# The second expert layer computed turned, and turned back by TensorE one tile later

### What does this kernel compute?

```python
def ffn(x, Wg, bg, W1, b1, W2, b2):            # x: 4096 rows of 128, E=8 experts, H=512, K=2
    topk_scores, topk_idx = jax.lax.top_k(x @ Wg.T + bg, 2)
    topk_probs = jax.nn.softmax(topk_scores, axis=-1)
    combine = jnp.sum(topk_probs[..., None] * jax.nn.one_hot(topk_idx, 8), axis=-2)
    for e in range(8):
        h = jax.nn.relu(x @ W1[e].T + b1[e])
        y = h @ W2[e].T + b2[e]
        out = out + combine[..., e:e + 1] * y
    return out

x = x + gnn(layernorm(x), adj, ...)            # a 4096 x 4096 masked, tanh'ed adjacency times features
x = x + ffn(layernorm(x), ...)
```

### What was edited?

The second layer's operands change sides: the weights are held and the hidden values are streamed, 256 columns at a time, so the result has the features on the partitions (13 matmuls in place of 26, over the same number of columns). VectorE copies it out of the bank (`yt_out`), TensorE turns it back in two float32 transposes after the next tile's first layer (`turn_y`), and ScalarE scales the tile that was turned, one tile later than before. `yt` lies in a free part of `abuf`.

```diff
--- before.py
+++ after.py
@@ -100,6 +100,7 @@
 
         a_flat = abuf[:, :, :, :].rearrange("p a b c -> p (a b c)")
         xld = a_flat[:, 0:NX * 2 * ROW].rearrange("p (n s w) -> p n s w", n=NX, s=2)
+        yt = a_flat[:, 5120:5120 + 2 * TS].rearrange("p (q s) -> p q s", q=2)
         ysb = a_flat[:, 2560:2560 + NX * TS].rearrange("p (n s d) -> p n s d", n=NX, s=2)
         yin = t_flat.rearrange("p (g k c d) -> p g k c d", g=NK, k=2, d=D)
         t_half = t_flat[:, 5632:8192].bitcast(fp16)
@@ -316,6 +317,8 @@
         s_h = sem("s_h")
         s_relu = sem("s_relu")
         s_hs = sem("s_hs")
+        s_yt = sem("s_yt")
+        s_ytc = sem("s_ytc")
         s_y = sem("s_y")
         s_yo = sem("s_yo")
         s_sc = [sem(f"s_sc{i}") for i in range(NX)]
@@ -975,15 +978,23 @@
                                              0.0, hh[:, q, hb, :].rearrange("p h s -> p (h s)"),
                                              ALU.max, ALU.subtract).then_inc(s_hs, 1)
 
+            def yt_out(t, q):
+                dve.wait_ge(s_yt, t + 1)
+                dve.tensor_copy(yt[:, q, :], bank[6 + q][:, 0:TS]).then_inc(s_ytc, 1)
+
             copy_x(0, 0, fresh=True)
             copy_x(1, 1, fresh=True)
             for t in range(F0):
                 cut_h(t, t % 2)
+                if t:
+                    yt_out(t - 1, (t - 1) % 2)
                 copy_x(t + 2, t % 2)
             with dve.Fori(0, (NT - F0) // 2) as g:
                 for j in range(2):
                     cut_h(g * 2 + F0 + j, (F0 + j) % 2)
+                    yt_out(g * 2 + F0 + j - 1, (F0 + j - 1) % 2)
                     copy_x(g * 2 + F0 + 2 + j, (F0 + j) % 2)
+            yt_out(NT - 1, (NT - 1) % 2)
 
 
             for g in range(NK):
@@ -1116,7 +1127,7 @@
 
             def relu_h(t, q, fresh=False):
                 if not fresh:
-                    act.wait_ge(s_y, t - 1)
+                    act.wait_ge(s_yt, t - 1)
                 for half in range(2):
                     act.wait_ge(s_h, t * 2 + half + 1)
                     act.activation(hh[:, q, half * 2:half * 2 + 2, :].rearrange("p h s -> p (h s)"),
@@ -1125,20 +1136,21 @@
             def y_out(t, u, q):
                 act.wait_ge(s_y, t + 1)
                 for s in range(2):
-                    last = act.activation(ysb[:, u, s, :], bank[6 + q][:, s * D:(s + 1) * D], ACT.Copy,
+                    last = act.activation(ysb[:, u, s, :], bank[6 + q][:, TS + s * D:TS + (s + 1) * D], ACT.Copy,
                                           scale=xld[:, u, s, D + 1:D + 2])
                 last.then_inc(s_yo, 1)
 
             for t in range(F0):
                 relu_h(t, t % 2, fresh=t < 2)
-                if t:
-                    y_out(t - 1, (t - 1) % NX, (t - 1) % 2)
+                if t > 1:
+                    y_out(t - 2, (t - 2) % NX, (t - 2) % 2)
             with act.Fori(0, NG) as g:
                 for j in range(NX):
                     t = F0 + j
                     relu_h(g * NX + t, t % 2)
-                    y_out(g * NX + t - 1, (t - 1) % NX, (t - 1) % 2)
-            y_out(NT - 1, (NT - 1) % NX, (NT - 1) % 2)
+                    y_out(g * NX + t - 2, (t - 2) % NX, (t - 2) % 2)
+            for t in range(NT - 2, NT):
+                y_out(t, t % NX, t % 2)
 
 
             for g in range(NK):
@@ -1375,23 +1387,27 @@
                         last.then_inc(s_h, 1)
 
             def layer2(t, q, e, fresh=False):
+
                 if not fresh:
                     pe.wait_ge(s_yo, t - 1)
-                for s in range(2):
-                    pe.matmul(bank[6 + q][:, s * D:(s + 1) * D], ones_h[:, :],
-                              b2_hl[:, bass.ds(e, 1), :].rearrange("p o d -> p (o d)"),
-                              start=(s == 0), stop=False, skip_group_check=True)
+                dst = bank[6 + q][:, 0:TS]
+                pe.matmul(dst, b2_hl[:, bass.ds(e, 1), :].rearrange("p o d -> p (o d)"),
+                          ones_h[:, :].rearrange("p (o s) -> p o s", o=1).to_broadcast([P, 2, P]),
+                          start=True, stop=False)
                 for hb in range(HB):
                     if hb % 2 == 0:
                         pe.wait_ge(s_hs, t * 2 + hb // 2 + 1)
                     hi = w2h[:, bass.ds(e, 1), hb, :].rearrange("p o d -> p (o d)")
                     lo = w2l[:, bass.ds(e, 1), hb, :].rearrange("p o d -> p (o d)")
-                    for s in range(2):
-                        dst = bank[6 + q][:, s * D:(s + 1) * D]
-                        hs, ls = hh[:, q, hb, s * P:(s + 1) * P], hl[:, q, hb, s * P:(s + 1) * P]
-                        pe.matmul(dst, hs, hi, start=False, stop=False, skip_group_check=True)
-                        pe.matmul(dst, hs, lo, start=False, stop=False, skip_group_check=True)
-                        last = pe.matmul(dst, ls, hi, start=False, stop=(hb == HB - 1), skip_group_check=True)
+                    pe.matmul(dst, hi, hh[:, q, hb, :], start=False, stop=False)
+                    pe.matmul(dst, hi, hl[:, q, hb, :], start=False, stop=False)
+                    last = pe.matmul(dst, lo, hh[:, q, hb, :], start=False, stop=(hb == HB - 1))
+                last.then_inc(s_yt, 1)
+
+            def turn_y(t, q):
+                pe.wait_ge(s_ytc, t + 1)
+                for s in range(2):
+                    last = pe.transpose(bank[6 + q][:, TS + s * D:TS + (s + 1) * D], yt[:, q, s * P:(s + 1) * P], ident[:, :])
                 last.then_inc(s_y, 1)
 
             for t in range(2):
@@ -1406,6 +1422,8 @@
                 pe.wait_ge(s_xl[(t + 2) % NX], ((t + 2) // NX + 1) * 16)
                 turn_x(t + 2, (t + 2) % NX, t % 2)
                 layer1(t + 1, (t + 1) % 2, experts[k + 1], fresh=t < 1)
+                if t:
+                    turn_y(t - 1, (t - 1) % 2)
                 layer2(t, t % 2, experts[k], fresh=t < 2)
             with pe.Fori(0, NG) as g:
                 experts = load_experts(nc, pe, g * NX + F0, NX + 1)
@@ -1414,7 +1432,9 @@
                     pe.wait_ge(s_xl[(t + 2) % NX], g * 16 + ((t + 2) // NX + 1) * 16)
                     turn_x(g * NX + t + 2, (t + 2) % NX, t % 2)
                     layer1(g * NX + t + 1, (t + 1) % 2, experts[j + 1])
+                    turn_y(g * NX + t - 1, (t - 1) % 2)
                     layer2(g * NX + t, t % 2, experts[j])
+            turn_y(NT - 1, (NT - 1) % 2)
 
 
 # ---- launch: one core; the host only lays the arrays out ----
```

### What did one profiled run look like?

How to read it: one execution, slowest core, us unless ns; L and a number is a source line. 1 busy time by engine, 2 the same in 40 slices (tenths; PEclk the granted TensorE clock), 3 DMA queues, 4 the chain that set the end, 5 groups by cost and what they waited for, 6 DMA issues and landing times.

```text
span 541.6 us, 9010 instructions
## 1 busy us (share of the span) xinstructions
PE 416.3 (77%) x2671; PEld 260.2 (48%) x2672; DVE 357.1 (66%) x835; ACT 339.6 (63%) x345; POOL 252.9 (47%) x421
## 2 busy tenths in 40 slices
PE   0899988997986899998394898220999898989800
PEld 0455433443432455444151443210799797989700
DVE  5984299977997995787393795742455455555435
ACT  2799977799967977999386794000456455555400
POOL 2079511006007718547548837752166646464600
PEclk9999999999899999999898898655799989898955
DMA  8577299876555764884465570113333223232078
GB/s 259 218 262 282 97 354 331 290 258 229 196 197 228 232 255 187 276 308 176 162 247 181 187 250 10 50 42 111 80 85 91 82 56 88 59 91 61 25 205 260
DMA packets 44695, 95.55 MB, mean 176 GB/s; under 512 B 5684, under 2 KB 32744, under 8 KB 36464
## 3 DMA queue, kind: packets, MB, share of 16 engines
q1 hardware_dynamic: 33472, 80.06, 43.2%
q0 software_dynamic: 6048, 12.72, 7.1%
q10 hardware_dynamic: 5136, 2.30, 1.5%
HBM read 83.28 MB, written 12.67 MB: 177 GB/s over the span
## 4 chain that ended last, share of the span: by engine, by line
PE 23%; issue 8%; DVE 7%; POOL 5%; SPq 4%; DMA 3%; ACT 0%; POOLq 0%; DVEq 0%
PE bank L1371 3%; PE bank L1372 3%; PE bank L1373 3%; PE bank L1394 3%; PE bank L1392 3%; PE bank L1393 3%; PE bank L1261 2%; SPq L455 2%; POOL routed_rows L564 2%; DVE marks L812 2%; POOL expert_rows L594 2%; PE bank L1359 2%; DMA tbuf<-expert_rows 1%; DVE nrm L736 1%; PE bank L1381 1%
## 5 line engine op out<-in xcount | busy, mean ns | idle before, releaser
L1261 PE MATMUL bank<-tbuf,g_sb 128*128 128x512 f32 x512 | 235.9, 609 | 4.8 <-ACT tbuf L1012 3.2
L1261 PEld LDWEIGHTS bank<-tbuf,g_sb 128*128 128x128 f32 x512 | 95.9, 195 | 115.3 <-issue 104.9
L812 DVE SCALAR_TENSOR_TENSOR marks<-abuf,marks 128x2048 bf16<-128x2048 int32 x56 | 128.2, 2289 | 1.1
L1008 ACT ACTIVATE tbuf<-abuf 128x2048 f32<-128x2048 f32 x64 | 121.4, 1898 | 10.1 <-DMA abuf<-in_adj_tiles 3.9
L1012 ACT ACTIVATE tbuf<-tbuf 128x2048 f32<-128x2048 f32 x64 | 122.3, 1910 | 2.0
L594 POOL DMA_INDIRECT expert_rows<-abuf x78 | 76.7, 983 | 69.6 <-ACT abuf L1128 40.7
L564 POOL DMA_INDIRECT routed_rows<-aug,slots x64 | 86.3, 1348 | 35.2 <-issue 19.9
L1122 ACT ACTIVATE tbuf<-bank 128x512 f16<-128x512 f32 x78 | 46.5, 597 | 46.1 <-PE bank L1373 44.8
L974 DVE SCALAR_TENSOR_TENSOR tbuf<-bank,tbuf 128x512 f16<-128x512 f32 x78 | 51.9, 690 | 35.1 <-ACT tbuf L1122 35.1
L1392 PE MATMUL bank<-w2h,tbuf 128*128 x312 | 57.0, 225 | 0.0
L1393 PE MATMUL bank<-w2l,tbuf 128*128 x312 | 56.9, 225 | 0.0
(11 more groups left out here) (222 smaller groups left out, 563.2 us busy)
## 6 DMA issues: line engine op xcount, KB each, us to landing
abuf<-in_adj_tiles SPq DMA_DIRECT2D x64, 1024.0 KB, 5.3
abuf<-routed_rows SPq DMA_DIRECT2D x41, 130.0 KB, 2.3
wstage<-in_w POOLq DMA_DIRECT2D x16, 256.0 KB, 4.5
tbuf<-expert_rows SPq DMA_DIRECT2D x16, 256.0 KB, 5.5
out<-xres ACTq DMA_DIRECT2D x8, 256.0 KB, 5.1
expert_rows<-abuf POOLq DMA_INDIRECT x78, 2.3
routed_rows<-pad SPq DMA_DIRECT2D x9, 130.0 KB, 3.0
routed_rows<-aug,slots POOLq DMA_INDIRECT x64, 3.8
```

The costliest lines, as they stand in the source:

```text
L812: dve.scalar_tensor_tensor(mark, bits_in, 1.0, mark, ALU.min, ALU.add).then_inc(s_raw, 1)
L1008: act.activation(tbuf[:, n % NBUF, :, :], abuf[:, n % NBUF, :, :], ACT.Square).then_inc(s_sq, 1)
L1261: last = pe.matmul(ps_feat[ib % 2][:, :], g_sb[:, c, :], tbuf[:, buf, cc, :], start=(c == 0), stop=(c == C - 1))
```

### How fast was the old version?

| | |
|---|---|
| median of 3 runs | 541.36 us (539.7 to 542.06) |
| the profiled execution: its time, its span | 543.33 us, 541.6 us |
| PE busy | 416.3 us (77%) |
| DVE, ACT, POOL busy | 357.1, 339.6, 252.9 us |

### What did the forecast say?

TensorE was taken to bound the stage of the experts: 39 tiles x (0.27 - 0.03) = 9.4 us, plus 0.5 us for half-clock tiles and about 1 us at the end, together 11 us, so 552 us (547 to 556, 8 chances in 10).

### Did it help?

The kernel now needs 1.0% more time.

The changed kernel takes 546.58 us (545.0 to 548.18, 11 runs) against 540.84 us (538.54 to 544.35, 11 runs) before: ratio 1.0102, 95% interval 1.0075 to 1.013, so 4.1 to 7.0 us slower and 5.5 us by the ratio. The profiled execution took 547.88 us, its span 546.1 us.

A forecast was written before the change was run, and what follows sets the result against it.

The forecast's parts named there:

- That wide matmuls save next to nothing a tile: Second layer on TensorE: 13 matmuls of 256 columns take 1.42 us against 1.45 us for 26, saving 0.03 us a tile.
- The price of a turn: Two float32 transposes added on TensorE: 0.12 us each, with something for the change of type 0.27 us a tile.
- That the copy on VectorE is hidden: VectorE's copy after the second layer takes 0.42 us; its transposes come more than 1.3 us later, so it is hidden.
- The loop boundaries: TensorE's idle at three loop boundaries, 1.71 us in one window, and reduced clock behind; no change in the sum.
- the way in which the time could end on the other side: Shorter instruction stream removes all three boundary pauses and reduced clocks: 8 us back, about 544 us; 0.05 within 0.5%, 0.03 faster.
- That tiles at the half clock add 0.5 us: Stage of the experts: some four tiles run near the half clock, which adds about 0.5 us.
- The tail: End of the experts' stage: the last tile is copied, turned and scaled in a row before its stores, about 1 us more.

### Why the prediction had the direction right and twice the size

The forecast was 552 us, 11 us more than before; measured were 546.6 us, 5.5 us more by the ratio (4.1 to 7.0).

**The main cause of the slowdown is the turning back on TensorE**, which has no idle time in the steady part of this stage. The two float32 transposes hold it for 0.22 us a tile, and the wide matmuls give 0.03 us back: a tile takes 3.17 us instead of 2.985, 39 x 0.187 = 7.3 us. Runs with each half alone bear this out. With only the transposes added to the old kernel it became 8.9 us slower (7.2 to 10.6), against 39 x 0.22 = 8.6. With only the second layer turned and no turning back the kernel became 4.7 us faster than before (3.1 to 6.3).

**That wide matmuls save next to nothing a tile: right.** Thirteen of 256 columns take 1.42 us, 26 of 128 took 1.45. The start of one narrow matmul follows the last by 1.45 / 26 = 55.8 ns, that of a wide one by 109 ns. The Trainium skill (TensorE: Matmul & The Clock Gate, "Wait — 56ns, not 53.3ns?") has the columns at 2.4 GHz plus a fixed 2.5 ns or so for each matmul. The trace agrees: estimated from that page they are 53.3 + 2.5 = 55.8 ns and 106.7 + 2.5 = 109.2 ns.

**The price of a turn: the first mis-sized term.** The prediction took 0.27 us a tile for the two transposes, 0.24 from four of them in the first stage and the rest for the change of type. The change of type costs nothing that shows, and the pair took 0.22 us. The net 0.187 us a tile, instead of 0.24, makes 39 x 0.053 = 2.1 us less than forecast.

**That the copy on VectorE is hidden: right.** It takes 0.42 us and is over 0.9 us before the transposes that need it, in a tile read from the steady part. In the whole profile TensorE waited for it at two places, 1.3 us together, one of them at the very end.

**The loop boundaries: the step that failed.** The sum left them as they were, and spoke of them only as the way in which the time could end on the other side, with all three gone. They did change, by part of that:

- The idle stretches at the three boundaries shrank from 1.82, 1.87 and 1.88 us to 1.43, 1.60 and 1.63 us: 0.9 us.
- Behind such a stretch TensorE's granted clock can fall from 2.4 to 1.2 GHz for a while, which costs 1.6 us. Three profiles of the kernel before show 3, 1 and 1 falls behind three boundaries, five thirds of a fall on average. The changed kernel shows none in either of its two profiles, which chance alone would hardly give (at five falls in nine, six boundaries without one come about once in a hundred times). That is 5/3 x 1.6 = 2.7 us given back.

Together about 3.6 us that the sum did not have. Whether it is the shorter stretch or the new kind of matmul that keeps the clock up is not shown. For the stretch speaks the old kernel with seven of nine register reads moved from the top of the loop to behind its first tile. Its narrow matmuls stayed, its pause moved with the reads and was 1.55 to 1.61 us long, and its clock stayed up behind all three. It was 0.34% faster (0.14 to 0.55%), and its stage took 132.25 us, which is what the kernel before takes without its falls (135.05 - 2.7 = 132.4). But with a fall behind about one long stretch in two, three without one can be chance, about one time in ten.

**That tiles at the half clock add 0.5 us: nothing of it shows.** From the turning of the second tile to the first boundary the stage took 48.95 us before (mean of three profiles) and 51.64 us after (mean of two), 2.7 us more, where 15 tiles at 0.187 make 2.8.

**The tail: right.** The last tile's copy, turn and scaling stand in a row; from the last matmul to the first load of the last stage it is 1.2 us more (1 us forecast).

The sum with the measured terms: 7.3 + 1.2 - 0.9 - 2.7 = 4.9 us, against 5.5 us measured (4.1 to 7.0). Over the stage of all the profiles it is 139.66 us (mean of two) after and 135.05 us (mean of three) before, 4.6 us. From the first pair of profiles alone the stage grew by 2.75 us only, as that profile of before happened to have three falls, the most that were seen.

What stays open: why the stretch at the boundary is shorter after wide matmuls, and shorter by far (0.76 to 1.06 us) with the turning left out. The pause moved with the register reads, but reading the nine expert numbers twice did not lengthen it, so how it comes about isn't shown. Nor was a stretch of over 1.8 us behind wide matmuls tried, and it isn't shown that the clock would fall there.

### What carries over to other kernels?

On an engine without idle time, sides of a matmul are swapped for free only if the result can be used as it comes: columns streamed 256 at a time cost only 2% less than 128 at a time, and two turns of 0.11 us each a tile outweigh it at once. Where an engine pauses at a loop boundary, look at the granted clock behind the pause, and in more than one profile of the same kernel, before a change is held to leave it alone or to be credited with it. Moving register reads away from the top of a loop moved the pause with them here and did not save it: after a move, look for where the pause has gone.

### What did the hardware show?

Whether the clock falls behind a pause is partly a matter of chance. In all eight profiles, of 11 idle stretches of 1.78 to 1.96 us in the loops six were followed by a granted clock of 1.2 GHz, and of 13 stretches of 0.76 to 1.74 us none; but nine of these 13 stand behind wide matmuls, so length and kind of matmul aren't told apart by the count. In one profile of the kernel before a stretch of 1.89 us was passed over and one of 1.88 us was not. The Trainium skill (TensorE: Matmul & The Clock Gate, "What's actually happening") says that the monitor's window runs freely and does not start anew with the kernel, so that the point at which the clock changes varies from run to run of one kernel; the three profiles of the kernel before, with 3, 1 and 1 falls, agree.
